# Rounding of the exponentials moved to DMA in an attention and expert kernel on one core

## The edit

The high part is rounded by a DMA that GpSimd issues (`e_f` f32 in SBUF to f16 in SBUF), but for the last four steps of a batch, of which VectorE rounds three and ScalarE one. There are six f32 buffers (two of them lie in `x_all`, whose tokens are loaded again after the attention), six f16 buffers for the high parts and four for the remainders, and the values are multiplied six steps after the scores. VectorE sums the two value halves straight from PSUM and takes the reciprocal of the row sums there; GpSimd has no sums left. The copy of q from PSUM goes from VectorE to ScalarE. Waits follow suit where they are not shown.

```diff
-    LAG = 4
-    NEF, NEP = 4, 4
+    LAG = 6
+    NEF, NHI, NLO = 6, 6, 4
...
-        e_f = sb("e_f", [P, NEF, QB], f32)
-        e_h, e_l = (sb(n, [P, NEP, QB], f16) for n in ("e_h", "e_l"))
-        ov = sb("ov", [P, QT, VW], f32)
+        e_f = sb("e_f", [P, 4, QB], f32)
+        e_h, e_l = (sb(n, [P, 4, QB], f16) for n in ("e_h", "e_l"))
+        e_x = sb("e_x", [P, 2, QB], f16)
...
+        XT = NT - (NEF - 4) * QB // D
+        whole = [e_f[:, i, :] for i in range(4)]
+        whole += [x_all[:, XT + i * TG:XT + (i + 1) * TG, :].rearrange("p t d -> p (t d)") for i in range(NEF - 4)]
+        high = [e_h[:, i, :] for i in range(4)] + [e_x[:, i, :] for i in range(2)]
+        low = [e_l[:, i, :] for i in range(NLO)]
...
-        ps_O = bank(4, 4).rearrange("p (b c) -> p b c", c=BANK)[:, :, 0:2 * VW].rearrange(
-            "p b (q c) -> p b q c", c=VW)
+        ps_O = bank(4, 4).rearrange("p (b c) -> p b c", c=BANK)[:, :, 0:2 * VS].rearrange(
+            "p b (q c) -> p b q c", c=VS)[:, :, :, 0:VW]
+        ps_OV = bank(4, 4).rearrange("p (b c) -> p b c", c=BANK)[:, :, 0:2 * VS].rearrange(
+            "p b (q s c) -> p b q c s", q=2, s=2)[:, :, :, 0:DH, :]
...
+        ALL = H * STEPS
+        END = 4
+
+        def act_casts(s):
+            return s % ALL == ALL - 3
+
+        def dve_casts(s):
+            return s % ALL >= ALL - END and not act_casts(s)
+
+        def dma_casts(s):
+            return not act_casts(s) and not dve_casts(s)
+
+        def casts(by, s):
+            return sum(by(i) for i in range(s + 1))
+
+        def slot_casts(s):
+            return sum(dma_casts(i) for i in range(s % NHI, s + 1, NHI))
...
+            for b in range(0, NB):
+                for i in range(NEF - 4):
+                    at = XT + i * TG
+                    sp.wait_ge(s_El, max(s for s in range((b + 1) * ALL) if s % NEF == 4 + i) + 1)
+                    sp.dma_start(x_all[:, at:at + TG, :], x_d[:, b * NT + at:b * NT + at + TG, :]).then_inc(s_xr, 16)
...
-                def unit_sums(u):
-                    unit = b * H * NQB + u
-                    pool.wait_ge(s_Oev, 2 * unit + 2)
-                    pool.tensor_tensor(attn[:, u * QT:(u + 1) * QT, :], ov[:, :, 0:DH], ov[:, :, DH + 1:], ALU.add).then_inc(s_att, 1)
-                    pool.tensor_copy(lsum[:, u * QT:(u + 1) * QT], ov[:, :, DH]).then_inc(s_sum, 1)
-
-                for u in range(0, H * NQB - 1):
-                    unit_sums(u)
+                for s in range(b * ALL, (b + 1) * ALL):
+                    if dma_casts(s):
+                        pool.wait_ge(s_E, s + 1)
+                        if s - NHI + 1 > 0:
+                            pool.wait_ge(s_PV, s - NHI + 1)
+                        if s < NHI:
+                            pool.wait_ge(s_init, 16)
+                        pool.dma_start(high[s % NHI], whole[s % NEF]).then_inc(s_cast[s % NHI], 16)
...
+                def move_q(n, at):
+                    if n == 0:
+                        act.wait_ge(s_wf, 2)
+                    act.wait_ge(s_T2, n + 1)
+                    act.activation(q_T[:, :].rearrange("p (h n) -> p h n", h=H)[:, :, at * P:(at + 1) * P],
+                                   ps_TQ.rearrange("p (h n) -> p h n", h=H), ACT.Copy).then_inc(s_qe, 1)
...
-                    act.activation(e_f[:, k % NEF, :], ps_S[k % 2], ACT.Exp, bias=bias_of(h), scale=CESC).then_inc(s_E, 1)
-
-                    j = k - 1
-                    if j in ACT_H:
-                        if s - NEP > 0:
-                            act.wait_ge(s_PV, s - NEP)
-                        act.wait_ge(s_E, s)
-                        act.activation(e_h[:, j % NEP, :], e_f[:, j % NEF, :], ACT.Copy).then_inc(s_EhA, 1)
+                    act.activation(whole[s % NEF], ps_S[s % 2], ACT.Exp, bias=bias_of(h), scale=CESC).then_inc(s_E, 1)
+
+                    j = s - 1
+                    if j >= b * ALL and act_casts(j):
+                        act.wait_ge(s_PV, j - NHI + 1)
+                        act.wait_ge(s_E, j + 1)
+                        if j < NHI:
+                            act.wait_ge(s_init, 16)
+                        act.activation(high[j % NHI], whole[j % NEF], ACT.Copy).then_inc(s_EhA, 1)
...
-                def move_q(n, at):
-                    dve.wait_ge(s_T2, n + 1)
-                    dve.tensor_copy(q_T[:, :].rearrange("p (h n) -> p h n", h=H)[:, :, at * P:(at + 1) * P],
-                                    ps_TQ.rearrange("p (h n) -> p h n", h=H)).then_inc(s_qe, 1)
...
                 def parts(hh, h, k):
                     s = hh * STEPS + k
-                    if s - NEP + 1 > 0:
-                        dve.wait_ge(s_PV, s - NEP + 1)
-                    if k in ACT_H:
-                        dve.wait_ge(s_EhA, hh * len(ACT_H) + act_h(k) + 1)
+                    if s - NLO + 1 > 0:
+                        dve.wait_ge(s_PV, s - NLO + 1)
+                    if act_casts(s):
+                        dve.wait_ge(s_EhA, casts(act_casts, s))
+                    elif dve_casts(s):
+                        dve.wait_ge(s_E, s + 1)
+                        dve.wait_ge(s_PV, s - NHI + 1)
+                        dve.tensor_copy(high[s % NHI], whole[s % NEF]).then_inc(s_EhD, 1)
+                        dve.wait_ge(s_EhD, casts(dve_casts, s))
                     else:
-                        dve.wait_ge(s_E, s + 1)
-                        dve.tensor_copy(e_h[:, k % NEP, :], e_f[:, k % NEF, :]).then_inc(s_EhD, 1)
-                        dve.wait_ge(s_EhD, hh * (STEPS - len(ACT_H)) + k - act_h(k) + 1)
-                    dve.tensor_tensor(e_l[:, k % NEP, :], e_f[:, k % NEF, :], e_h[:, k % NEP, :], ALU.subtract).then_inc(s_El, 1)
-
-                def move_out(unit):
+                        dve.wait_ge(s_cast[s % NHI], 16 * slot_casts(s))
+                    dve.tensor_tensor(low[s % NLO], whole[s % NEF], high[s % NHI], ALU.subtract).then_inc(s_El, 1)
+
+                def move_out(unit, local):
                     dve.wait_ge(s_PV, unit * NT + NT)
-                    if unit > 0:
-                        dve.wait_ge(s_sum, unit)
-                    if unit == 0:
-                        dve.wait_ge(s_init, 16)
                     if unit == b * H * NQB and b:
                         dve.wait_ge(s_sc, b * NT * 16)
+                    if unit == 0:
+                        dve.wait_ge(s_wl2, NE * KH)
+                    sums = rl[:, local * QT:local * QT + QT]
+                    dve.reciprocal(sums.rearrange("p (b q) -> p b q", q=2), ps_O[:, :, :, DH]).then_inc(s_Oev, 1)
                     for i in range(2):
-                        dve.tensor_copy(ov[:, i * QT // 2:(i + 1) * QT // 2, :].rearrange("p (b q) c -> p b q c", q=2),
-                                        ps_O[:, 2 * i:2 * i + 2, :, :]).then_inc(s_Oev, 1)
+                        at = local * QT + i * QT // 2
+                        dve.tensor_reduce(attn[:, at:at + QT // 2, :].rearrange("p (b q) c -> p b q c", q=2),
+                                          ps_OV[:, 2 * i:2 * i + 2, :, :, :], AX.X, ALU.add).then_inc(s_Oev, 1)
 
                 def factors(unit, local):
 
-                    dve.wait_ge(s_sum, unit + 1)
+                    dve.wait_ge(s_Oev, 3 * unit + 1)
                     r = rl[:, local * QT:local * QT + QT]
-                    l = lsum[:, local * QT:local * QT + QT]
-                    dve.reciprocal(r, l).then_inc(s_rl, 1)
-                    dve.wait_ge(s_rl, 2 * unit + 1)
-                    dve.tensor_scalar(r, r, CIV, None, ALU.mult).then_inc(s_rl, 1)
+                    dve.tensor_scalar(r, r, CIV, None, ALU.mult).then_inc(s_rl, 2)
...
-                        for e, w in ((e_h, VW), (e_l, DH + 1)):
-                            ins = pe.matmul(ps_O[:, q // 2, q % 2, 0:w], e[:, k % NEP, q * P:(q + 1) * P], v_mm[:, at, 0:w],
+                            if 3 * unit - 1 + q // (QT // 2) > 0:
+                                pe.wait_ge(s_Oev, 3 * unit - 1 + q // (QT // 2))
+                        for e, w in ((high[s % NHI], VW), (low[s % NLO], DH + 1)):
+                            ins = pe.matmul(ps_O[:, q // 2, q % 2, 0:w], e[:, q * P:(q + 1) * P], v_mm[:, at, 0:w],
```

More of the change, by code:

```diff
@@ L59, in build @@
         attn = sb("attn", [P, H * NQB * QT, DH], f32)
-        lsum = sb("lsum", [P, H * NQB * QT], f32)
-        e_f = sb("e_f", [P, NEF, QB], f32)
-        e_h, e_l = (sb(n, [P, NEP, QB], f16) for n in ("e_h", "e_l"))
-        ov = sb("ov", [P, QT, VW], f32)
+        e_f = sb("e_f", [P, 4, QB], f32)
+        e_h, e_l = (sb(n, [P, 4, QB], f16) for n in ("e_h", "e_l"))
+        e_x = sb("e_x", [P, 2, QB], f16)
         y_h, y_l = (sb(n, [P, KH, TG * P], f32r) for n in ("y_h", "y_l"))
@@ L145, in build @@
         tid = sb("tid", [P, NB * NT], u32)
-        absent = ov[:, :, :].rearrange("p t d -> p (t d)")[:, 0:RW].bitcast(u32)
+        absent = e_x[:, :, :].rearrange("p s n -> p (s n)")[:, 0:2 * RW].bitcast(u32)
```

(50 more changed lines are left out.)

## What the kernel has to compute

```python
xn = _layernorm(_layernorm(x), ln_gamma, ln_beta)          # inner layernorm without weights
q, k, v = (proj(w) for w in (w_q, w_k, w_v))                # b h n 64
qn = _rmsnorm(q, q_gamma) * dh ** (-0.5)
kn = _rmsnorm(k, k_gamma)
sim = jnp.einsum('bhid,bhjd->bhij', qn, kn)
attn = jax.nn.softmax(sim, axis=-1)
out = jnp.einsum('bhij,bhjd->bhid', attn, v)                # then w_o, b_o
x = x + _layernorm(out @ w_o.T + b_o)
# expert of highest score for each token
chosen = jnp.argmax(jnp.einsum('bsh,eh->bse', _layernorm(x), gate_w), axis=-1)
x = x + _layernorm(xl + expert_out[chosen])                 # xl = _layernorm(x)
```

## Where the time went without the edit

| | |
|---|---|
| three runs | 815.44, 815.09, 810.41 us |
| the profiled execution | 810.5 us, span 808.6 us |
| busy share: PE, DVE, ACT, POOL | 84%, 88%, 76%, 27% |
| mean granted TensorE clock | 0.932 |
| 60 to 120 us (projection, batch 0): busy PE, DVE, ACT | 45.46, 53.31, 41.38 us |
| 392 to 450 us (projection, batch 1): busy PE, DVE, ACT | 53.87, 53.48, 39.68 us |
| of it VectorE's copy of q from PSUM, L789 | 12 of 412 ns |
| 180 to 340 us (attention): VectorE's copies to `ov`, L876 | 12 of 685 ns |
| last outputs of a batch: VectorE idle before L884, behind GpSimd's row sums L362 | 1.35 us |

### Its profile

The page is one execution under the profiler, slowest core; times in us unless marked ns, Lnnn a source line. Parts: engine busy times, 40 slices in busy tenths (PEclk is TensorE's granted clock), DMA queues, the critical chain, the costliest instruction groups (busy, mean ns, idle before and its releaser), DMA issues.

```text
span 808.6 us, 17718 instructions
## 1 busy us (share of the span) xinstructions
PE 675.8 (84%) x6797; PEld 477.0 (59%) x6797; DVE 712.0 (88%) x1333; ACT 612.5 (76%) x934; POOL 216.2 (27%) x284
## 2 busy tenths in 40 slices
PE   4978869999999999783999699999999997914882
PEld 2655636666666666572666456666666665714772
DVE  4799968999999999897899779999999999892884
ACT  3366769999999999572576699999999996731562
POOL 2245660110111012405433301001110114252775
PEclk9599979999999999995999889999999999965997
DMA  7900000000000000014000000000000000024461
GB/s 238 274 15 1 1 1 2 1 2 2 2 2 2 2 2 2 1 53 125 34 2 0 1 2 2 2 1 2 2 2 2 2 2 2 0 73 139 142 186 42
DMA packets 20295, 27.61 MB, mean 34 GB/s; under 512 B 3056, under 2 KB 17650, under 8 KB 19956
## 3 DMA queue, kind: packets, MB, share of 16 engines
q1 hardware_dynamic: 15908, 15.93, 7.1%
q0 software_dynamic: 3456, 8.45, 2.9%
q10 hardware_dynamic: 848, 2.10, 0.7%
HBM read 12.72 MB, written 14.79 MB: 34 GB/s over the span
## 4 chain that ended last, share of the span: by engine, by line
DVE 56%; PE 20%; issue 13%; ACT 7%; POOL 2%; DMA 1%; SPq 0%; DVEq 0%; POOLq 0%; ACTq 0%
DVE e_l L865 27%; PE banks L1077 9%; DVE e_h L863 9%; PE banks L1129 3%; ACT e_h L560 2%; DVE ov L876 2%; ACT e_f L553 2%; PE banks L1215 2%; DVE x_all L915 2%; DVE e_l L774 1%; PE banks L1314 1%; DVE e_h L744 1%; DVE ss L755 1%; PE banks L1229 1%; DVE st L928 1%
## 5 line engine op out<-in xcount | busy, mean ns | idle before, releaser
L865 DVE TENSOR_TENSOR e_l<-e_f,e_h 128x1024 f16<-128x1024 f32 x256 | 319.7, 1277 | 15.9 <-ACT e_h L560 10.6
L553 ACT ACTIVATE e_f<-banks,nbias,c_ 128x1024 f32<-128x1024 f32 x256 | 301.5, 1219 | 20.6 <-PE banks L1215 13.3
L1215 PE MATMUL banks<-q_T,k_T 128*128 128x512 f16 x1024 | 263.7, 383 | 2.9 <-ACT e_f L553 2.3
L1229 PE MATMUL banks<-v_mm,e_h 128*128 128x129 f16 x2048 | 212.6, 220 | 24.7 <-DVE e_l L865 24.7
L1229 PEld LDWEIGHTS banks<-v_mm,e_h 128*128 128x128 f16 x2048 | 182.6, 97 | 65.0 <-DVE e_l L865 42.8
L1229 PE MATMUL banks<-v_mm,e_l 128*128 128x65 f16 x2048 | 205.4, 192 | 0.0
L1229 PEld LDWEIGHTS banks<-v_mm,e_l 128*128 128x128 f16 x2048 | 180.8, 98 | 23.1
L560 ACT ACTIVATE e_h<-e_f 128x1024 f16<-128x1024 f32 x128 | 136.8, 1068 | 0.0
L1215 PEld LDWEIGHTS banks<-q_T,k_T 128*128 128x128 f16 x1024 | 84.1, 98 | 72.8 <-ACT e_f L553 5.4
L361 POOL TENSOR_TENSOR attn<-ov 128x512 f32<-128x512 f32 x16 | 22.9, 1430 | 377.6 <-DVE ov L876 377.6
L863 DVE CAST e_h<-e_f 128x1024 f16<-128x1024 f32 x128 | 91.0, 711 | 0.0
(11 more groups left out here) (254 smaller groups left out, 1093.0 us busy)
## 6 DMA issues: line engine op xcount, KB each, us to landing
rows_d<-ov SPq DMA_DIRECT2D x1, 5180.0 KB, 23.4
k_T<-rows_d SPq DMA_DIRECT2D x20, 259.0 KB, 3.2
x_all<-x SPq DMA_DIRECT2D x8, 512.0 KB, 4.5
attn<-weT ACTq DMA_DIRECT2D x1, 2048.0 KB, 8.1
q_T<-wqkvT SPq DMA_DIRECT2D x1, 768.0 KB, 6.4
out<-k_T POOLq DMA_INDIRECT x40, 2.6
rows_d<-k_T,rowat POOLq DMA_INDIRECT x32
q_T<-woT SPq DMA_DIRECT2D x1, 256.0 KB, 5.9
```

The costliest lines, as they stand in the source:

```text
L553: act.activation(e_f[:, k % NEF, :], ps_S[k % 2], ACT.Exp, bias=bias_of(h), scale=CESC).then_inc(s_E, 1)
L865: dve.tensor_tensor(e_l[:, k % NEP, :], e_f[:, k % NEF, :], e_h[:, k % NEP, :], ALU.subtract).then_inc(s_El, 1)
L1215: ins = pe.matmul(ps_S[k % 2][:, c * BANK:(c + 1) * BANK], kt, q_T[:, h * N + at:h * N + at + BANK], start=(a == 0), stop=(a == 1), skip_g ...
L1229: ins = pe.matmul(ps_O[:, q // 2, q % 2, 0:w], e[:, k % NEP, q * P:(q + 1) * P], v_mm[:, at, 0:w], start=(j == 0 and q % 2 == 0 and w == V ...
```

## Expected

VectorE and ScalarE were taken to bound the attention before, TensorE at 1.56 us a step after. 815 - 20 (steps) - 5 (q copies) - 4 (GpSimd's sums, idle time) + 3 (value products) = 789 us; predicted 788, range 770 to 828.

## Measured

The kernel now needs 3.1% less time.

The changed kernel takes 788.58 us (785.08 to 791.89, 4 runs) against 815.1 us before (810.41 to 815.44): ratio 0.9687, 95% interval 0.9625 to 0.9749. The profiled execution took 786.14 us, span 784.4 us.

A forecast was written before the change was run, and what follows sets the result against it.

The forecast's parts named there:

- VectorE and ScalarE set the pace before: Attention before the change: these two engines, splitting the exponentials, set the 1.64 us step, with TensorE close behind at 1.56 us.
- TensorE bounds the step at 1.56 us afterwards: Attention after the change: TensorE needs 1.56 us from one step's scores to the next and sets the pace.
- The rounding taken off the two engines brings 20 us: Attention: with all rounding off VectorE and ScalarE, 256 steps each get 0.08 us shorter, 20 us in total.
- the rounding at 0.5 us a step for either engine: Attention: VectorE and ScalarE each lose 0.5 us of work a step, though the step itself shortens by only 0.08 us.
- Copies of q, 5 us: Projections: the copies cost VectorE 13 us, but TensorE is as busy there in batch 1, so 5 us gained.
- Start and end of a batch, 1 us less in all: Batch ends: GpSimd's sums falling away gain some 4 us; two more steps of value products give 3 us back.
- The DMA's price, 1.2 us for 512 KB: Attention: each further 512 KB rounded by DMA costs 1.2 us, if casting inside SBUF costs no more than the loads.
- The rival, 1.9 us a step: Attention: casting DMA moves only 274 GB/s and sets the pace, kernel about 870 us; slower by over 1% had 0.21.
- The latency of 4.5 us is covered by six buffers: Attention: six buffers, about 9 us, cover the rounding DMA's latency of 4.5 us.

## Review

### Why the prediction held in its total, and where its steps did not

The main cause first. Before, the work that VectorE and ScalarE share paced the attention at 26.39 us for 16 steps, 1.65 us a step. The change takes enough of it away for TensorE to set the pace, at 24.91 us or 1.56 us a step. Two parts of the change bring this. One moves the sums of the value halves from GpSimd to VectorE, the other moves the rounding to DMA. With only the first and the copy of q on ScalarE the kernel took 798.2 us against 811.1 before (ratio 0.9848, 0.9774 to 0.9922), with everything 788.58 us (0.9687). In the profiled executions the two attentions with their ends fell from 441.0 to 434.2 us with the sums moved, to 432.2 with six buffers and a lag of six steps as well, and to 422.0 with the DMA. So of their 19.0 us the DMA brought about 10 and the sums about 7.

**VectorE and ScalarE set the pace before: right.** With half of the score matmuls left out the kernel before took 811.76 us against 810.88.

**TensorE bounds the step at 1.56 us afterwards: right.** The trace shows 1.56 us and TensorE busy 80.00 of 80 us. With half of the score matmuls left out, the changed kernel fell by 34 us to 754.46.

**The rounding taken off the two engines brings 20 us: the step that failed.** The gain of the pace was 23.7 us, and only part of it came from the rounding. The sums on GpSimd were counted only at the end of a batch, with 4 us, as if they cost nothing elsewhere. They slowed VectorE's subtractions beside them, a pair from 2.36 to 3.14 us once in 16 steps. Doing GpSimd's addition twice in the kernel before made it 13 us slower (ratio 1.0161), which shows that an addition beside them costs time. With the sums moved to VectorE, four buffers and a lag of four steps as before and the rounding still shared, the two stretches of exponentials fell by 6.8 us; the copy of q, which was moved too, lies outside them. Six buffers and a lag of six steps gave nothing more in the time (797.0 us, ratio 0.9854). Rounding by DMA on top of it took 8 to 14 us more (8.4 by the medians, 13.6 by the ratios, 0.0167 x 815). The prediction also put the rounding at 0.5 us a step for either engine; in the profile of before it is 0.53 us for ScalarE (136.8 us over 256 steps) and 0.36 us for VectorE (91.0 us).

The Trainium skill, SBUF — State Buffer, section Who interferes with whom, says that a VectorE instruction with two inputs in SBUF contends with a GpSimd instruction that reads SBUF, under an exclusive lock, so that the one issued later is blocked. The trace agrees for VectorE: its subtraction reads two tensors of SBUF, started 0.55 us after an addition of 1.47 us, 0.92 us before that addition ended, and the pair grew by 0.78 us. But the addition that came first was longer too, 1.47 us against 1.10 with VectorE idle, and what held it is not shown. The rounding by VectorE, one input, kept its 0.68 us beside the addition; beside GpSimd's multiplications at the end of a batch, a rounding took 1.53 us.

**Copies of q, 5 us: about right.** By the traces the projections fell by about 4 us, a number no better than 2 us, as their length varies between executions of the same code. No run moved the copy alone.

**Start and end of a batch, 1 us less in all: wrong in size and sign.** The forecast took off 4 us for GpSimd's sums and added 3 us for two more steps of value products. The attentions with their ends gained 19.0 us where their pace alone gained 23.7, so starts and ends cost 4.7 us more. From the last exponential to the output projection it is 14.9 and 14.0 us instead of 9.3. The same 14.0 us are there without any DMA when the lag is six steps, and 9.3 with a lag of four. Company plays a part here too: in the last steps of the first batch GpSimd multiplies the finished outputs with the reciprocals, beside VectorE's last subtractions:

```profile
307.74 7.18 DVE L890 TENSOR_TENSOR e_l<-e_f,e_h 128x1024 f16<-128x1024 f32 x4
```

```profile
307.92 7.91 POOL L393 TENSOR_TENSOR q_T<-attn,rl 128x512 f32<-128x512 f32 x4 [0.37 <-DVE rl L909]
```

Four subtractions take 7.18 us there and took 5.01 us in a run with no such company. Right behind, TensorE waits 3.8 us in all for remainders. The kernel before has the same multiplications beside its last steps (7.38 us for four), so this is no new work; what it costs in either kernel was not run.

That 788 us came so near is in part luck: the pace gave 3.7 us more than counted, starts and ends took 5.7 us more, and the two errors nearly cancel.

**The DMA's price, 1.2 us for 512 KB: not shown right, likely too low, and it did not matter.** It was worked out from plain loads. At 1.56 us a step a price of 1.2 us would keep the DMA engines busy 0.77 of the time, and the share read 0.94. With half of the scores left out, a step took 1.40 us, the casts landed after 5.0 instead of 3.8 us, and the share read 1.08, so that it reads some per cent too high. The price is at most 1.40 us. The DMA's margin at 1.56 us was then at least 0.16 us of a step, and whether it reached the 0.36 us counted on is not shown. The rival, 1.9 us a step, is ruled out by the 1.40 us (its own step gives 789 + 256 x 0.34 = 876 us rather than 870).

**The latency of 4.5 us is covered by six buffers: not by them alone.** With six buffers but four steps between scores and value products the changed kernel took 846.54 us, slower than before (ratio 1.0421). What has to cover the latency as well is the distance at which TensorE comes back for the value products; VectorE waited for the DMA, TensorE for VectorE and ScalarE for TensorE. Why a step took 1.81 us there and not 1.6 to 1.65 is open. So the change could have come out 4% slower with one constant left as it was, a case that the forecast did not name.

### What to carry to other kernels

When an engine is full, look at what runs beside its instructions, and compare the mean of one group with and without company: a side job on GpSimd can be off every chain of waits and still lengthen the engine that sets the pace. Work moved to a DMA pays only if its throughput fits in the new step and its latency fits in the distance to the consumer; check both, and widen the distance together with the move. To learn which engine paces a stage, cut one engine's work and see whether the time moves: 34 us in one kernel, none in the other.

### What the runs showed of the hardware

A GpSimd addition that reads SBUF lengthened a pair of VectorE's two-input subtractions by 0.78 us, and a second addition by 0.91 us more. The addition itself took 1.47 us beside them and 1.10 us with VectorE idle, GpSimd's small copy 1.18 us against 0.19. Casting DMAs, f32 to f16 inside SBUF, did not lengthen the subtractions: in 180 to 260 us their mean is 1223 ns beside them and 1221 to 1222 ns without them. One such DMA ran every 1.40 us, 512 KB read and 256 KB written, or 374 GB/s read and 187 GB/s written, and took GpSimd 0.53 us to issue. The profile counts only the written side (170 GB/s at 1.56 us a step), so that its GB/s understates how much the engines have to do. The busy share errs the other way, as it read 1.08 in one run.
